# A recurrence stepped in halves of its channels, expert numbers loaded by fours, and a wider spacing of the picked groups

## The edit

Four parts. TensorE loads four expert numbers from SBUF into four registers with one instruction, in three sets of registers in turn, instead of one number at a time. The picks, mixes, turns and adds of two groups are spread over three slots instead of two, and the recurrence of a segment begins in slot 26 instead of 22. The recurrence step is done in two halves of 128 channels: TensorE goes over k outside and m inside, and each half of gate, sum and state has its own semaphore count, on ScalarE and VectorE. For that the two halves of the z product lie in two PSUM banks instead of two quartets in two banks, so the z product of a quartet is formed whole in the slot before its first step, after the last gate of the quartet before.

```diff
@@ -29,6 +29,8 @@
 NG = TOK // P
 NBS = 2 * SEG // P + NE - 1
 NU = (NBS + 1) // 2
+NID = 4
+NBT = (NBS + NID - 1) // NID * NID
 RING = 8
 NCG = 4
 SLOTS = 4 * NU
...
@@ -165,7 +167,7 @@
             gate_of = sb("gate_of", [P, NSEG, NGS, NE], f32, o)
             slot_of = sb("slot_of", [P, 2, NG], i32, o)
             gate_at = sb("gate_at", [P, 2, NG], f32, o)
-            expert = sb("expert", [1, NSEG * NBS], i32, o)
+            expert = sb("expert", [1, NSEG, NBT], i32, o)
         l0w = sb("l0w", [P, L0W])
         wq = l0w[:, 0:DH * 9 * N].rearrange("p (k q n) -> p k q n", k=DH, q=3)
         wo2 = l0w[:, DH * 9 * N:L0W].rearrange("p (q d) -> p q d", q=2)
...
@@ -383,7 +385,7 @@
             return range(b, min(b + 2, NBS))
 
 
-        START = 22
+        START = 26
 
         def rec_start(J):
             return SLOTS * (J // J_SEG + 1) + START + 2 * NQ * (J % J_SEG)
...
@@ -399,7 +401,7 @@
                     if slot == z + 2 * t + 1:
                         ev += [("state", NQ * J + t), ("row", NQ * J + t)]
 
-                copied, rounded, by_hi, by_lo = (-3, -3, -1, -1) if J % J_SEG == 0 else (-7, -5, -4, -2)
+                copied, rounded, by_hi, by_lo = (-3, -3, -1, -1) if J % J_SEG == 0 else (-7, -5, -1, -1)
                 if slot == z + copied:
                     ev.append(("copy", J))
                 if slot == z + rounded:
...
@@ -416,21 +418,25 @@
 
             return slot // SLOTS - 1, slot % SLOTS
 
+
+        PICK_AT = [4 + 3 * (T // 2) + T % 2 for T in range(NGS)]
+        MIX_AT = [9 + 3 * (T // 2) + T % 2 for T in range(NGS)]
+
         def picks_at(slot):
             s, q = seg_slot(slot)
-            return [(s, T) for T in range(NGS) if 0 <= s < NSEG and q == 4 + T]
+            return [(s, T) for T in range(NGS) if 0 <= s < NSEG and q == PICK_AT[T]]
 
         def mixes_at(slot):
             s, q = seg_slot(slot)
-            return [(s, T) for T in range(NGS) if 0 <= s < NSEG and q == 8 + T]
+            return [(s, T) for T in range(NGS) if 0 <= s < NSEG and q == MIX_AT[T]]
 
         def turns_at(slot):
             s, q = seg_slot(slot)
-            return [(s, p) for p in range(NGS // 2) if 0 <= s < NSEG and q == 10 + 2 * p]
+            return [(s, p) for p in range(NGS // 2) if 0 <= s < NSEG and q == 11 + 3 * p]
 
         def adds_at(slot):
             s, q = seg_slot(slot)
-            return [(s, p) for p in range(NGS // 2) if 0 <= s < NSEG and q == 11 + 2 * p]
+            return [(s, p) for p in range(NGS // 2) if 0 <= s < NSEG and q == 12 + 3 * p]
 
         def sends_at(slot):
 
...
@@ -716,7 +722,7 @@
 
             def add_row(n):
                 J, t = n // NQ, n % NQ
-                wait(pool, state_ready, n + 2)
+                wait(pool, state_ready, DH * (n + 2))
                 if t == 0:
                     wait(pool, out_saved[J % 2], 16 * (J // 2))
                 pool.tensor_tensor(out=o4[:, J % 2, :, t, :], in0=z4s[:, J % 2, :, t, :], in1=hid[:, :, :],
...
@@ -881,17 +887,17 @@
 
             def step_gate(n):
                 J, t = n // NQ, n % NQ
-                wait(act, step_product, n + 1)
                 for m in range(DH):
-                    last = act.activation(th[:, m, :], PS[:, BZ[J % 2], m * FT + t * B:m * FT + (t + 1) * B], ACT.Tanh,
-                                          bias=sc[:, 8 + m:9 + m], scale=0.5)
-                last.then_inc(step_tanh, 1)
+                    wait(act, step_product, DH * n + m + 1)
+                    act.activation(th[:, m, :], PS[:, BZ[m], t * B:(t + 1) * B], ACT.Tanh,
+                                   bias=sc[:, 8 + m:9 + m], scale=0.5).then_inc(step_tanh, 1)
 
             def step_state(n):
-                wait(act, step_sum, n + 1)
                 wait(act, state_leaked, n + 1)
                 wait(act, row_added, n)
-                act.activation(hid[:, :, :], uz[:, :, :], ACT.Tanh).then_inc(state_ready, 1)
+                for m in range(DH):
+                    wait(act, step_sum, DH * n + m + 1)
+                    act.activation(hid[:, m, :], uz[:, m, :], ACT.Tanh).then_inc(state_ready, 1)
 
             act.wait_ge(bias_ready, 1)
             for t in range(NT):
...
@@ -1172,7 +1178,7 @@
                     step(dve.tensor_reduce(out=owner[:, :], in_=passed[:, :, :, :].rearrange("p s b e -> p (s b) e"),
                                            op=ALU.add, axis=AX.X))
                     prev()
-                    dve.tensor_scalar(expert[:, :], owner[:, :], NE - 1.0, None, ALU.min).then_inc(experts_ready, 1)
+                    dve.tensor_scalar(expert[:, :, 0:NBS], owner[:, :].rearrange("p (s b) -> p s b", s=NSEG), NE - 1.0, None, ALU.min).then_inc(experts_ready, 1)
                     step(dve.tensor_tensor(out=part[:, :, :], in0=place[:, :, :],
                                            in1=later[:, :].unsqueeze(2).broadcast_to([P, NG, NE]), op=ALU.is_equal))
                     prev()
...
@@ -1240,16 +1246,17 @@
 
             def gate_step(n):
                 J, t = n // NQ, n % NQ
-                wait(dve, step_tanh, n + 1)
-                dve.scalar_tensor_tensor(out=uz[:, :, :], in0=th[:, :, :], scalar=1.0, in1=z4s[:, J % 2, :, t, :],
-                                         op0=ALU.add, op1=ALU.mult).then_inc(step_gated, 1)
-                wait(dve, step_gated, n + 1)
                 wait(dve, state_leaked, n + 1)
-                dve.scalar_tensor_tensor(out=uz[:, :, :], in0=uz[:, :, :], scalar=0.5, in1=hl[:, :, :],
-                                         op0=ALU.mult, op1=ALU.add).then_inc(step_sum, 1)
+                for m in range(DH):
+                    wait(dve, step_tanh, DH * n + m + 1)
+                    dve.scalar_tensor_tensor(out=uz[:, m, :], in0=th[:, m, :], scalar=1.0, in1=z4s[:, J % 2, m, t, :],
+                                             op0=ALU.add, op1=ALU.mult).then_inc(step_gated, 1)
+                    wait(dve, step_gated, DH * n + m + 1)
+                    dve.scalar_tensor_tensor(out=uz[:, m, :], in0=uz[:, m, :], scalar=0.5, in1=hl[:, m, :],
+                                             op0=ALU.mult, op1=ALU.add).then_inc(step_sum, 1)
 
             def leak(n):
-                wait(dve, state_ready, n + 1)
+                wait(dve, state_ready, DH * (n + 1))
                 dve.tensor_tensor(out=hl[:, :, :], in0=hid[:, :, :],
                                   in1=sc[:, 6:8].unsqueeze(2).broadcast_to([P, DH, B]),
                                   op=ALU.mult).then_inc(state_leaked, 1)
...
@@ -1291,7 +1298,7 @@
                     mix(s, T)
                 for what, n in rec_events(slot):
                     if what == "copy" and n == 0:
-                        dve.tensor_copy(hid[:, :, :], condT[:, :, :]).then_inc(state_ready, 1)
+                        dve.tensor_copy(hid[:, :, :], condT[:, :, :]).then_inc(state_ready, DH)
                         leak(0)
                     if what == "step":
                         gate_step(n)
...
@@ -1481,14 +1488,22 @@
                                      stop=T == NGS - 2, skip_group_check=True)
                 last.then_inc(ranked, 1)
 
+
+            expert_regs = [[pe.alloc_register(f"expert{q}_{i}") for i in range(NID)] for q in range(3)]
             expert_of = {}
+            sets = [0]
 
             def turn_blocks(U):
                 if U == 0:
                     pe.wait_ge(experts_ready, 1)
-                for b in blocks_of(U):
-                    i = (U // NU) * NBS + b
-                    expert_of[U, b] = pe.value_load(expert[0:1, i:i + 1], min_val=0, max_val=NE - 1)
+                s, b0 = U // NU, blocks_of(U)[0]
+                if b0 % NID == 0:
+                    regs = expert_regs[sets[0] % 3]
+                    sets[0] += 1
+                    n = min(NID, NBS - b0)
+                    pe.load(regs[0:n], expert[0:1, s, b0:b0 + n])
+                    for i in range(n):
+                        expert_of[U - b0 // 2 + (b0 + i) // 2, b0 + i] = pe.snap(regs[i], min_val=0, max_val=NE - 1)
                 pe.wait_ge(blocks_loaded[U % 3], 16 * (U // 3 + 1))
                 wait(pe, block_rest, U - 1)
                 if U < 2:
...
@@ -1549,13 +1564,13 @@
 
             def z_hi_pe(J):
                 wait(pe, z_rounded, J + 1)
-                wait(pe, step_tanh, NQ * (J - 1))
+                wait(pe, step_tanh, DH * NQ * J)
                 for m in range(DH):
                     w = slice(m * P, (m + 1) * P)
                     for k in range(DH):
                         z_h = z4h[:, k, :, :].rearrange("p t b -> p (t b)")
-                        o = PS[:, BZ[J % 2], m * FT:(m + 1) * FT]
-                        pe.matmul(o, wzh[:, k, w], z_h, start=m == 0 and k == 0, stop=False, skip_group_check=True)
+                        o = PS[:, BZ[m], 0:FT]
+                        pe.matmul(o, wzh[:, k, w], z_h, start=k == 0, stop=False, skip_group_check=True)
```

(15 more changed lines are left out.)

## The computation

```python
def _L2_cond_ref(x, t_emb, W_router, router_bias, s_w1, s_w3, s_w2, r_w1, r_w2):
...
    _, topk_idx = jax.lax.top_k(sel_scores, TOP_K)
...
    for e in range(N_EXPERTS):
        h = jax.nn.gelu(x_flat @ r_w1[e].T, approximate=False)
        routed_out = routed_out + h @ r_w2[e].T * gates_full[:, e:e + 1]
    out = (shared_out + routed_out) / (N_SHARED + TOP_K)
    return out.reshape(Bn, Tn, C)

def _L3_cond_ref(h_t, z, W, b, alpha):
...
    leak = 1.0 - alpha

    def step(h, z_t):
        gate = jax.nn.sigmoid(h @ Wh.T + z_t @ Wz.T + b)
        h_new = jnp.tanh(h * leak + gate * z_t)
        return (h_new, h_new)
```

## The kernel as it stood

| what | value |
|---|---|
| median of three runs | 950.15 us |
| lowest and highest | 946.91, 951.17 us |
| the profiled execution's own time | 947.54 us |
| its span | 945.8 us |
| its mean granted TensorE clock | 0.886 |
| TensorE busy | 764.7 us (81%) |
| VectorE busy | 559.2 us (59%) |
| ScalarE busy | 423.0 us (45%) |
| GpSimd busy | 344.3 us (36%) |

### One profiled run, no edit

One profiled execution on the slowest core, in us unless ns is written; L12 is line 12 of the kernel. 1 busy time (PEld: TensorE's weight loads), 2 busy tenths in 40 slices (PEclk: granted clock), 3 DMA queues, 4 the chain that ended last, 5 costly groups with the idle time before them and its releaser, 6 DMA issues.

```text
span 945.8 us, 14854 instructions
## 1 busy us (share of the span) xinstructions
PE 764.7 (81%) x5102; PEld 675.1 (71%) x5102; DVE 559.2 (59%) x978; ACT 423.0 (45%) x802; POOL 344.3 (36%) x381
## 2 busy tenths in 40 slices
PE   6817657899999999999999678769977996993565
PEld 6704437678788888888878477759967996982565
DVE  2427762987868888878786334355554555453222
ACT  2337643546564646464624133316533552650232
POOL 2650330433333334333331567752261235226221
PEclk9958767999989999999999889989998998995555
DMA  9842009400000000000002358743252235323000
GB/s 372 303 159 90 23 0 365 169 1 23 1 23 0 24 0 23 1 23 1 30 1 79 114 186 262 237 137 101 92 155 90 89 113 146 102 73 86 20 23 23
DMA packets 63960, 88.91 MB, mean 94 GB/s; under 512 B 5521, under 2 KB 53393, under 8 KB 63889
## 3 DMA queue, kind: packets, MB, share of 16 engines
q1 hardware_dynamic: 57456, 71.00, 22.2%
q0 software_dynamic: 6144, 16.79, 5.7%
q10 hardware_dynamic: 288, 0.17, 0.1%
HBM read 47.05 MB, written 40.89 MB: 93 GB/s over the span
## 4 chain that ended last, share of the span: by engine, by line
PE 56%; issue 11%; ACT 9%; POOL 9%; DVE 8%; DMA 6%; SPq 2%; POOLq 0%; ACTq 0%; DVEq 0%
PE PS L1308 13%; PE PS L1309 12%; PE PS L1310 12%; PE PS L1576 7%; POOL picked L704 4%; DMA stage<-in_wst_dram 3%; PE PS L1499 2%; POOL sorted_x L690 2%; DMA picked<-sorted_y,slot_of 2%; PE PS L1521 2%; PE PS L1379 1%; POOL w2l L638 1%; ACT gates L799 1%; PE PS L1427 1%; PE PS L1558 1%
## 5 line engine op out<-in xcount | busy, mean ns | idle before, releaser
L1308 PE MATMUL PS<-xh,w13h 128*128 128x512 f32 x256 | 105.2, 411 | 8.7 <-DVE xl L1084 8.7
L1309 PE MATMUL PS<-xl,w13h 128*128 128x512 f32 x256 | 104.0, 406 | 0.0
L1310 PE MATMUL PS<-xh,w13l 128*128 128x512 f32 x256 | 103.1, 403 | 0.0
L645 POOL TENSOR_TENSOR cnd<-cnd,gates 128x512 f32<-128x512 f32 x16 | 22.9, 1429 | 215.7 <-ACT cnd L799 215.7
L1576 PE MATMUL PS<-hid,whT 128*128 128x64 f32 x512 | 81.5, 312 | 21.0 <-ACT hid L894 20.8
L1576 PEld LDWEIGHTS PS<-hid,whT 128*128 128x128 f32 x512 | 76.1, 227 | 26.4 <-ACT hid L894 26.1
L722 POOL TENSOR_TENSOR o<-z,hid 128x128 f32<-128x128 f32 x64 | 32.0, 501 | 160.3 <-ACT hid L894 155.8
L690 POOL DMA_INDIRECT sorted_x<-ring,slot_of x64 | 63.1, 986 | 63.1 <-DVE slot_of L1165 31.9
L818 ACT ACTIVATE hh<-hbuf 128x512 fp32r<-128x512 f32 x64 | 40.2, 628 | 85.2 <-DVE hbuf L1093 79.6
L1204 DVE TENSOR_TENSOR bl<-PS,bh 128x512 fp32r<-128x512 f32 (+1 forms) x48 | 32.1, 669 | 72.4 <-ACT bh L848 72.0
L1308 PE MATMUL PS<-x1h,w1h 128*128 128x256 f32 x192 | 58.4, 304 | 19.3 <-ACT gates L799 12.1
(11 more groups left out here) (210 smaller groups left out, 2284.2 us busy)
## 6 DMA issues: line engine op xcount, KB each, us to landing
sorted_x<-zero SPq DMA_DIRECT2D x4, 2944.0 KB, 19.5
rows_in<-sorted_x SPq DMA_DIRECT2D x44, 256.0 KB, 3.1
sorted_y<-by SPq DMA_DIRECT2D x44, 256.0 KB, 2.3
stage<-in_wst_dram SPq DMA_DIRECT2D x16, 512.0 KB, 3.4
Xs<-in_xs_dram SPq DMA_DIRECT2D x8, 512.0 KB, 9.7
Tz<-in_tz_dram SPq DMA_DIRECT2D x8, 512.0 KB, 10.5
xT<-in_xt_dram SPq DMA_DIRECT2D x8, 512.0 KB, 9.0
x_rows<-rowbuf SPq DMA_DIRECT2D x16, 256.0 KB, 2.4
```

The source lines that it names most:

```text
L1308: pe.matmul(o, wh, bh, start=first, stop=False, **kw)
L1309: pe.matmul(o, wh, bl, start=False, stop=False, **kw)
L1310: return pe.matmul(o, wl, bh, start=False, stop=last, **kw)
```

## Timing with the edit

The kernel now needs 2.7% less time.

The changed kernel takes 921.32 us (median of four runs, 919.69 to 925.3) against 949.72 us before: a ratio of 0.9725, 95% interval 0.9694 to 0.9756, or 26 us by the ratio. The forecast was 932 us, range 920 to 944.

A forecast was written before the change was run, and what follows sets the result against it. The routed-expert stage was taken as bound alternately by TensorE, with recurrence steps mixed in, and by GpSimd's picks at segment starts. Terms 12 + 1 + 2 + 8 - 5 = 18 us took 950 to 932 us, range 920 to 944.

The forecast's parts named there:

- The picks: Segment starts, TensorE waiting for GpSimd's picks: a last turn four slots later fills the wait, 4.75 us at most, three segments.
- The later start: Before the last block: two recurrence steps fewer, which hide under the picks in the tail, gaining 2 us.
- The loads: Block pairs standing 0.83 us for two expert numbers: GpSimd takes part back; 12 us together with the picks, 1 us elsewhere.
- The tail: 16 bare steps after the last block: 0.9 us less each, 14.5 us, less 6.5 for exposed z products, gaining 8 us.
- The stage that recurrence steps share with routed blocks: Mixed stage: the wait on a quartet's last tanh costs perhaps 0.5 us at nine quartets, losing 5 us.
- The other side: Bunched z products cost 2 us at each of twelve quartets, delaying states; GpSimd swallows the rest: 956 us; slower given 0.06.

## Review

### Why the prediction had the right direction and too small a gain

The main cause: spreading the picked groups over three slots for two, with the recurrence starting four slots later. Done alone this takes 17 of the 26 us (ratio 0.9823, interval 0.9781 to 0.9866), and the later start by itself 5 of these (0.9946). The two other parts alone gained 3 us (the loads of four expert numbers at once, 0.997) and 2 (the steps in halves, 0.998); no run left out the spacing alone. The stage from the first block's turn to the last's fell from 296.1 to 283.9 us, of which TensorE's idle time made 3.0 us and its busy time 9.1, 7.4 of them for the same matmuls. In the two stretches where GpSimd fetches and no recurrence runs the granted clock rose from 0.91 and 0.90 to 1.00, that is, it no longer fell from 2.4 to 1.2 GHz. In the kernel before, TensorE stood 3.19 us before the last turn of mixed rows, and right behind it, from 717.80 to 722.00 us, the clock was 0.50, with TensorE busy 4.11 of 4.20 us and no wait left that could hide it. With the spacing the longest stand there was 1.68 us and the clock stayed at 1.00.

The Trainium skill, page "TensorE: Matmul & The Clock Gate", section "HAM oscillation — how this bites in real kernels", describes a kernel whose clock drops in each wait between short bursts, and reckons the loss as half of the time spent at the lower clock. By that rule an estimate from the clocks of this stage is 296.1 x 0.05 less 283.9 x 0.02, 9 us at most, since the standing time in it costs nothing; the 7.4 us of the rows lie within it. For the kernel with the loads alone the same estimate is 12 us at most, and its rows give 4.5.

No run held the clock fixed, so the split between idle and busy time is read from the traces, and only the total is measured by leaving parts out. Nor is the split a list of what each share is worth: in front of a wait that GpSimd sets, faster matmuls only make the wait longer.

The places of the prediction, in turn (the tail is the last recurrence, whose 16 bare steps run alone after the last block):

- **The picks: one more block pair of work in front of the last turn, in three segments, 4.75 us each at most.** The mechanism is right: GpSimd's 16 fetches set the pace, and work moved in front of the wait is free. With the later start in both kernels, the wider spacing shortened the stretch before the first recurrence step and the two between recurrences by 3.4, 3.2 and 4.4 us (106.68 to 103.24, 34.82 to 31.65, 36.20 to 31.81; one trace each). What was mis-sized is the price of a wait. It was counted as idle time alone, though the kernel before already had a clock of 0.90 in the stretch with the wait beside 1.00 in the next. Picks, loads and later start together were counted at 12, 1 and 2 us, 15 in all; with these three in and the steps left whole the kernel took 925.98 us, 23 less. In its stage idle time fell by 11.2 us and busy time for the same matmuls by some 6. Another 2 us lie before the stage, which no run explains. That spacing and later start came out near the most that the sum allowed for them, 17 us against 16 (three times 4.75, and 2), is in part luck, as the clock stood nowhere in the sum.
- **The later start: two steps fewer before the last block, 2 us, once.** Measured alone it is worth 5 us (0.9946, interval 0.9922 to 0.9969). Its trace, of its slowest execution, shows the mechanism at about the size that was said: the stretch before the first recurrence step is 4.1 us longer and the fetch in the tail 5.9 shorter, 1.8 us net. Where the other 3 us lie was not shown.
- **The loads: GpSimd stays the limit and takes their gain back.** Right for the loads alone, and by more than one way. They ended 21 us of standing and gained 3 us (0.997): half of it became waits for the mixed rows, which grew from 20.6 to 31.1 us, and the clock in the stage was 0.91 where it had been 0.95, which cost 4.5 us of busy time. With the spacing in place they are worth more, and the prediction gave them about nothing there. One wait that they lengthened stays in the changed kernel: 8.4 us at the first fetches, where the longest had been 2.8 with the spacing alone. With whole steps they bring 6 us (0.9823 to 0.9758), with steps in halves 14 (0.9878 to 0.9725; 11 in the traces up to the first bare step), since with single loads the halves cost time that they do not cost with loads by fours. The intervals of all four are wide. One microsecond was counted for loads outside the fetches; the three recurrences among routed blocks fell from 138.9 to 135.4 us with them, 3.5. The 0.83 us for two expert numbers was the standing of one place: over the stage it was 21.3 us in 32 places, 0.67 each.
- **The tail: steps shorter by 0.9 us, 14.5 us in all, less 6.5 for the z products, 8 us left.** The second term is right: a step over a quartet's bound took 5.16 us against 2.90, 2.26 more where 2.2 was said, three times. The first is not. A step fell from 3.57 to 2.90 us, 0.67, and by 0.16 more for the first of each quartet, and sixteen steps have 15 intervals. Before, two of these took 3.00 and 2.70 us, 1.4 less than the others, as the clock was still high (0.80 over the two, 0.50 behind them). So 15 times 0.67 and 4 times 0.16, less 3 times 2.26 and less 1.4, leave 2.5 us: 49.65 us from the first bare step to the last instead of 52.11. Of the 0.9 us of one step, the product was to give 0.49 and gave 0.43, the tanh 0.26 and gave 0.13, the rest 0.15 and gave 0.12.

These are the lines by form of the tail, first ScalarE's state and VectorE's gate before, then after:

```profile
L894 ACT ACTIVATE hid<-uz 128x128 f32<-128x128 f32 x16 | 4.9, 309 | 10.9 <-DVE uz L1248 10.9
L1244 DVE SCALAR_TENSOR_TENSOR uz<-th,z 128x128 f32<-128x128 f32 x16 | 4.7, 292 | 40.0 <-ACT th L886 40.0
```

```profile
L900 ACT ACTIVATE hid<-uz 128x64 f32<-128x64 f32 x32 | 8.2, 256 | 5.7 <-DVE uz L1255 4.7
L1252 DVE SCALAR_TENSOR_TENSOR uz<-th,z 128x64 f32<-128x64 f32 x32 | 7.1, 221 | 33.9 <-ACT th L892 33.9
```

Half the elements save 53 of 309 ns on ScalarE and 71 of 292 on VectorE. From the start of the first tanh to the start of the gate it is 0.42 us, where 0.55 had been. The Trainium skill, page "ScalarE: Activation LUTs", section "Rules for kernel authors", has about 0.3 us for each activation and 0.83 ns for each element. By its slope 64 elements fewer save 0.05 us, an estimate with which the trace agrees.

- **The stage that recurrence steps share with routed blocks: 0.5 us lost at each of nine quartet bounds, 5 us.** This hangs on the loads, which the prediction did not see. With single loads, from the stage's first turn to the first bare step, the halves cost 4.2 us without the spacing (344.43 to 348.63) and 4.1 with it (330.88 to 334.94), though only 0.8 and 1.8 of these lie in the three recurrences among routed blocks. With the loads by fours they cost nothing (324.23 and 323.98; one trace of each kernel). So the halves net about 3 us in the whole change, which is what 8 less 5 would be, by two errors that cancel. Alone they measure 0.998 (0.9957 to 1.0003), not separable from no change.
- **The other side: z products bunched behind a tanh cost 2 us at each of twelve quartets, 956 us.** The wait of the z products for the tanh was 1.3 us in all in the window that holds the mixed stage. Only in the tail, where nothing else can fill it, is it 2.3 us a time.

### What to carry to other kernels

When one engine sets the pace for a while, move the point at which the others need its result behind work that they have anyway, and price each wait of TensorE twice: the idle time, and the matmuls behind it that run at 1.2 GHz. Removing a stand on the waiting side of such a pace-setter can gain almost nothing by itself (3 us of 21 here) and more once the wait is covered (6 to 14). A chain cut in halves saves its matmuls' share and little on ScalarE and VectorE, whose instructions here kept three quarters or more of their time at half the width; work that used to hide in its gaps must be counted as exposed.

### What the runs showed of the hardware

- TensorE's turn of block rows stood behind two single loads of a register from SBUF in its own queue: 0.8 to 1.1 us each over most of the first segment, 21.3 us in 32 places over the stage. With four registers in one load, every second unit, 0.9 us remained in two places: not half, but nearly all of it was gone, in the units with a load too.
- Less idle time can come with a lower clock. With the loads alone TensorE had 5.9 us less idle time in the stage and a clock of 0.91 instead of 0.95. Its three longest stands were 6.9, 4.2 and 3.6 us, where they had been 4.2, 3.2 and 2.4; with the spacing alone they were 2.8, 2.1 and 2.1, and the clock 0.98. The longest stand alone does not decide: the changed kernel has one of 8.4 us, the next of 2.3 and 2.1, and a clock of 0.96. That the stands set the clock was not tested by itself.
